# ScalarE seeds every attention bank with its bias, and four expert chunks are weighed ahead of the second norm

## Chip, cores and metric

One Trainium2 chip, one core of it. The metric is the device time of one execution in microseconds. Of several runs the median is given.

## What is computed

Sixteen sequences of 128 tokens with 128 features go through one layer. A norm, a cross attention with 16 heads of 8 features and an ALiBi-like bias that depends only on the head and on the distance, a residual; a second norm, then a mixture of 16 experts (the best 2 per token, with the probabilities as weights) beside a shared expert, and a second residual.

```python
def _L0_xattn_ref(q, k, v, Wq, bq, Wk, bk, Wv, bv, Wo, bo):
    Q = proj(q, Wq, bq); K = proj(k, Wk, bk); V = proj(v, Wv, bv)
    scores = jnp.einsum('bhid,bhjd->bhij', Q, K) / math.sqrt(DH)
    scores = scores + _alibi_bias(L, scores.dtype)[None]   # m[h] * softplus(1000 + |i - j|)
    attn = jax.nn.softmax(scores, axis=-1)
    x = jnp.einsum('bhij,bhjd->bhid', attn, V)
    return x.transpose(0, 2, 1, 3).reshape(B, L, D) @ Wo.T + bo

def _L0_ffn_ref(x, Wr, Wg, Wu, Wd, Sg, Su, Sd):
    shared = jax.nn.silu(xf @ Sg) * (xf @ Su) @ Sd
    probs = jax.nn.softmax(xf @ Wr, axis=-1)
    topk_p, topk_i = jax.lax.top_k(probs, K)
    ...
    y = jax.nn.silu(xf @ wg) * (xf @ wu) @ wd              # for each expert
    return acc + y * c[:, None]

x = x + _L0_xattn_ref(_layernorm(x), ctx_1024, ctx_1024, ...)
x = x + _L0_ffn_ref(_layernorm(x), ...)
```

## The kernel before

The kernel is written with one instruction list for each engine and semaphores between them; nothing is reordered, so the order in the text is the order of work. The sixteen sequences form eight groups of two (the two are the halves b = 0 and 1). After the first group's attention come seven steps f = 0 to 6 (`run_steps`). In step f the experts of group f run beside the attention of group a = f + 1, the query and key projections of p = f + 2 and the first norm of q = f + 3. A last part does the experts of group 7 alone.

Attention in a step (names of the functions in the code):

- `scores(a,b,g)`: four heads of group g into one of two banks ps_s; VectorE's `row_max` takes the maximum of each row. For g = 0 a matmul of the distances with the slopes adds a coarse bias first (line 379).
- `shift_T`, `shift_copy` and a transfer carry the maxima as two more rows into the stacks.
- `scores_T(a,b,g)`: the transposed scores with bias and shift into one of two banks ps_st; ScalarE's `exponential` reads them. Three of the eight banks of a step are not biased by matmuls but seeded: `seed_first` on ScalarE for (0,0), `seed` on VectorE for (1,0) and (1,1), copies of bias_T.
- `weigh_values`, `values_copy`, `values_T`, `row_sums`, `normalise`, `attention_T`, `attention_copy`, `project_out`, `residual1` for each half b.

Second norm: `norm2_stats` and `norm2_mean` on VectorE, `inverse_deviation2` on GpSimd, `norm2` (writes x2n) on ScalarE, `expert_in_T` on TensorE, then `x2_high` (x_hi, ScalarE) and `x2_low` (x_lo, VectorE).

Experts: nine chunks c = 0 to 8 of 128 hidden features, 8 being the shared expert. `up` (six matmuls), `tanh` on ScalarE, `gate` and `hidden` on VectorE. The router's weights go through `route` 0 to 6 to cw on VectorE, `weights_T` (line 502) and `weights_copy` to DRAM, and come back spread over the partitions as crep by four transfers, two for chunks 0 to 3 (s_crep[0]) and two for chunks 4 to 7 (s_crep[1]). GpSimd's `weigh_experts(f, pair)` multiplies two chunks of hid by crep, in the step after; `down` adds the chunk to ps_dn (line 554).

GpSimd's list in a step is: pairs 1, 2, 3 of group f - 1, `add_bo`, `copy_ctx`, `inverse_deviation1`, then `inverse_deviation2(a, 0)`, pair 0 of group f, `inverse_deviation2(a, 1)`. SyncE issues the transfers in one list, those of crep behind the two transfers of the query stack and the one that writes cw.

## Time and profile before

| what | value |
|---|---|
| median of 3 runs | 233.81 us (232.51 to 236.10) |
| the profiled execution | 234.2 us, of which the span is 232.4 us |
| TensorE busy (matmuls) | 214.3 us, 92% of the span |
| TensorE busy (weight loads) | 176.3 us, 76% |
| VectorE busy | 176.2 us, 76% |
| ScalarE busy | 118.9 us, 51% |
| GpSimd busy | 74.1 us, 32% |
| mean granted clock of TensorE | 0.992 of full |

Busy time of an engine is the union of its instructions. Matmuls are pipelined and their ends modelled, so TensorE's pace is read from start to start. In the rows below a line of a timeline has the start, the duration, the engine, the line of the kernel, the instruction with output and inputs, and in square brackets the idle time ahead of it with the instruction that ended it. Transfers are counted from issue to landing.

### The profile page before, as it was taken

How to read it: one execution, taken by the hardware profiler on the slowest of the kernel's cores; microseconds unless marked ns; L12 is line 12 of the kernel's file. 1: busy time of each engine (PE TensorE's matmuls, PEld its weight loads, DVE VectorE, ACT ScalarE, POOL GpSimd, SP SyncE). 2: the span in 40 equal slices, each digit the busy share in tenths (PEclk: the TensorE clock that was granted, in tenths of full speed). 3: DMA queues.
4: the chain of work that ended last, by engine and by line, in shares of the span. 5: the costliest groups of instructions: out<-in, count | busy, mean ns of one | idle time of the engine just before them, and what ended most of it. 6: DMA issues, size and time to landing. Idle time of an engine off the chain costs nothing.

```text
span 232.4 us, 6077 instructions
## 1 busy us (share of the span) xinstructions
PE 214.3 (92%) x1938; PEld 176.3 (76%) x1938; DVE 176.2 (76%) x612; ACT 118.9 (51%) x283; POOL 74.1 (32%) x178
## 2 busy tenths in 40 slices
PE   2979876979999999999999999999999999989995
PEld 2767454866888878977897779878897789868884
DVE  4589646895799769986799579967985797664891
ACT  8467546276344754374436643663457335763310
POOL 2520025000680139111941086106800590046000
PEclk9999999799999999999999999999999999999999
DMA  4564288134303280327032621434124600350000
GB/s 158 155 112 151 80 125 295 59 93 119 68 19 88 59 200 3 104 52 188 16 103 49 150 53 56 89 95 116 37 72 97 158 0 4 95 116 0 1 25 23
DMA packets 13079, 20.24 MB, mean 87 GB/s; under 512 B 2800, under 2 KB 9440, under 8 KB 12544
## 3 DMA queue, kind: packets, MB, share of 16 engines
q1 hardware_dynamic: 12624, 18.77, 32.2%
q10 hardware_dynamic: 432, 1.19, 1.5%
q8 instruction: 12, 0.20, 0.4%
q14 instruction: 11, 0.09, 0.1%
HBM read 16.03 MB, written 3.78 MB: 85 GB/s over the span
## 4 chain that ended last, share of the span: by engine, by line
PE 53%; issue 14%; DVE 13%; DMA 9%; POOL 4%; ACT 3%; SPq 2%; DVEq 0%; ACTq 0%; POOLq 0%
PE ps_up L526 10%; PE ps_m L554 8%; PE ps_pv L459 5%; PE ps_up L531 4%; PE ps_st L440 4%; DVE nmax L978 4%; DMA stacks_sb<-qk_dram 4%; PE ps_s L382 3%; PE ps_pv L466 3%; POOL hid L1325 2%; DVE tg L1082 2%; PE ps_m L481 2%; DMA wd_sb<-in_wd 2%; PE ps_up L323 2%; DMA qk_dram<-qk_parts 2%
## 5 line engine op out<-in xcount | busy, mean ns | idle before, releaser
L978 DVE TENSOR_REDUCE nmax<-ps_s 128x4 f32<-128x512 f32 x64 | 42.7, 683 | 2.7 <-PE ps_s L382 2.1
L750 ACT ACTIVATE probs<-ps_st 128x512 f32<-128x512 f32 x64 | 36.8, 591 | 11.1 <-PE ps_st L440 10.7
L802 ACT ACTIVATE th<-ps_up 128x256 f32<-128x256 f32 x72 | 27.7, 384 | 26.9 <-PE ps_up L531 26.3
L554 PE MATMUL ps_m<-wd_sb,hid 128*128 128x128 f32 x288 | 40.3, 278 | 0.2 <-DVE hid L1224 0.2
L1082 DVE SCALAR_TENSOR_TENSOR tg<-th,ps_up 128x256 f32<-128x256 f32 x72 | 29.8, 414 | 13.2 <-ACT th L802 12.7
L1325 POOL TENSOR_TENSOR hid<-hid,crep 128x256 f32<-128x256 f32 x54 | 37.7, 728 | 0.2 <-issue 0.2
L554 PEld LDWEIGHTS ps_m<-wd_sb,hid 128*128 128x128 f32 x288 | 36.2, 191 | 1.1 <-DVE hid L1224 0.4
L1088 DVE TENSOR_TENSOR hid<-tg,ps_up 128x256 f32<-128x256 f32 x72 | 29.7, 413 | 1.0
L526 PE MATMUL ps_up<-x_hi,wg_hi 128*128 128x256 f32 x72 | 26.3, 365 | 1.4 <-ACT x_hi L783 1.0
L1289 POOL TENSOR_TENSOR ve<-mv,eps_sb 128x1 f32<-128x1 f32 x16 | 3.0, 189 | 70.5 <-DVE mv L1029 70.5
L440 PE MATMUL ps_st<-stacks_sb 98*128 98x128 f16 x256 | 24.9, 220 | 0.7 <-DMA stacks_sb<-nmT 0.5
L1281 POOL TENSOR_TENSOR ve<-mv,eps_sb 128x2 f32<-128x2 f32 x8 | 1.5, 194 | 65.7 <-DVE mv L939 65.7
L440 PEld LDWEIGHTS ps_st<-stacks_sb 98*128 98x128 f16 x256 | 17.4, 97 | 5.9 <-issue 1.8
L382 PE MATMUL ps_s<-stacks_sb 96*128 96x128 f16 x256 | 20.9, 222 | 0.2 <-DVE nmax L978 0.2
L531 PE MATMUL ps_up<-x_lo,wg_hi 128*128 128x256 f32 x72 | 20.6, 286 | 0.0
L526 PE MATMUL ps_up<-x_hi,wu_lo 128*128 128x256 f32 x72 | 20.5, 285 | 0.0
L531 PE MATMUL ps_up<-x_lo,wu_hi 128*128 128x256 f32 x72 | 20.4, 284 | 0.0
L526 PE MATMUL ps_up<-x_hi,wu_hi 128*128 128x256 f32 x72 | 20.4, 283 | 0.0
L526 PE MATMUL ps_up<-x_hi,wg_lo 128*128 128x256 f32 x72 | 20.3, 282 | 0.0
L382 PEld LDWEIGHTS ps_s<-stacks_sb 96*128 96x128 f16 x256 | 17.4, 99 | 3.6 <-DVE nmax L978 0.9
L459 PE MATMUL ps_pv<-probs,v_aug 128*32 128x384 f32 (+1 forms) x256 | 17.1, 385 | 0.5 <-ACT probs L750 0.5
L526 PEld LDWEIGHTS ps_up<-x_hi,wg_hi 128*128 128x128 f32 x72 | 13.8, 192 | 4.5 <-issue 1.6
(148 smaller groups left out, 436.4 us busy)
## 6 DMA issues: line engine op xcount, KB each, us to landing
crep<-cw_dram SPq DMA_DIRECT2D x28, 256.0 KB, 4.6
stacks_sb<-qk_dram SPq DMA_DIRECT2D x32, 128.0 KB, 3.3
qk_dram<-qk_parts SPq DMA_DIRECT2D x16, 128.0 KB, 1.8
out_y<-x_all SPq DMA_DIRECT2D x8, 128.0 KB, 4.5
wg_sb<-in_wgT ACTq DMA_DIRECT2D x1, 576.0 KB, 3.4
wu_sb<-in_wuT ACTq DMA_DIRECT2D x1, 576.0 KB, 5.0
wd_sb<-in_wd SPq DMA_DIRECT2D x1, 576.0 KB, 4.3
x_all<-in_x SPq DMA_DIRECT2D x2, 256.0 KB, 4.2
```

The source lines that it names most:

```text
L382: last = mm(bank[:, o:o + P], qs[buf][0:ZROWS, h, b * P:(b + 1) * P], ks[buf][0:ZROWS, h, b * P:(b + 1) * P], start=(g > 0), stop=True, sk ...
L440: last = mm(bank[:, o:o + P], ks[buf][:, h, b * P:(b + 1) * P], qs[buf][:, h, b * P:(b + 1) * P], start=first, stop=True, skip_group_check ...
L459: last = mm(ps_pv[32 * c:32 * c + 32, r * 3 * P:(r * 3 + n) * P], v_aug[:, b, r, c, :], probs[:, b, h * P:(h + n) * P], start=True, stop=T ...
L526: mm(ps_up[c % 2][:, k, :], w[:, c, :], x2_hi[:], start=(k == 0 and n == 0), stop=False, skip_group_check=True)
L531: last = mm(ps_up[c % 2][:, k, :], hi[:, c, :], x2_lo[:], start=False, stop=True, skip_group_check=True)
L554: last = mm(ps_dn[:, b * P:(b + 1) * P], hid[:, buf, c, b * P:(b + 1) * P], wd_sb[:, c, :], start=(c == 0 and b == 0), stop=(c == SHARED), ...
L750: fn(probs[:, b, g * HG * P:(g + 1) * HG * P], scores_bank(a, g)[:], ACT.Exp).then_inc(exp_sb, 1)
L802: fn(th[:, c % 2, :], ps_up[c % 2][:, 0, :], ACT.Tanh, scale=0.5).then_inc(tanh_sb, 1)
L978: v.tensor_reduce(nmax[:, b, HG * g:HG * g + HG], ps_s[g % 2][:].rearrange("p (h j) -> p h j", h=HG), AX_X, ALU.max, negate=True).then_inc ...
L1082: v.scalar_tensor_tensor(out=tg[:, c % 2, :], in0=th[:, c % 2, :], scalar=1.0, in1=ps_up[c % 2][:, 0, :], op0=ALU.add, op1=ALU.mult).then_ ...
L1088: v.tensor_tensor(hid[:, buf, c, :], tg[:, c % 2, :], ps_up[c % 2][:, 1, :], ALU.mult).then_inc(hid_sb, 1)
L1325: g.tensor_tensor(hid[:, buf, c, :], hid[:, buf, c, :], crep[:, c, :], ALU.mult).then_inc(hc_sb, 1)
```

## The change

1. **Bias.** The bias matmul of `scores` is kept only for group 0. For the other groups ScalarE copies bias_T into ps_s[0] (`seed_scores`): for half 0 in the step before, between `values_copy(a,1)` and `attention_copy(a,1)`, for half 1 behind `x2_high`. The copies for (1,0) and (1,1) of the transposed scores move from VectorE to ScalarE, behind `weights_copy` and behind `tanh(f,5)` (`seed_second`).
2. **project_out(a,1)** moves from the end of a step to behind the first score matmuls of the next one.
3. **Chunks.** `down` of chunks 0 to 3 stands ahead of the third and fourth scores and of `expert_in_T` (before: 0 and 1), 4 and 5 behind it (before: 2). GpSimd weighs pair 0, then does `inverse_deviation2(a,0)`, weighs pair 1, then `inverse_deviation2(a,1)`.
4. **Order.** On ScalarE `norm2(a,0)` opens the next step and both `qk_high` stand between the two norms. On VectorE `qk_low`, `max_low`, `router_shift`, `norm1_stats`, `norm1_mean`, `norm1` and some `route` parts change places.
5. **Last part.** VectorE weighs chunks 4 and 5 of group 6 (before: 2 and 3), two chunks of `down` fewer stand among the ups.

```diff
@@ tensor: scores
-                else:
+                elif g > 0 or at_start(a):
                     pe.wait_ge(max_sb, n - 1)
-                if g == 0:
+                if g == 0 and not at_start(a):
+                    pe.wait_ge(seeds_sb, 2 * a - 1 + b)
+                elif g == 0:
                     mm(bank[:], dist16[:], slope_hi[:, 0:HG, :], start=True, stop=False, skip_group_check=True)
...
-                              start=(g > 0), stop=True, skip_group_check=True)
+                              start=(g > 0 and h == HG * g), stop=True, skip_group_check=True)
@@ tensor: step
                 scores(a, 0, 0, abuf)
+                project_out(f, 1)
                 scores(a, 0, 1, abuf)
                 if p is not None:
                     project_q(p)
                     project_k(p)
-                late_down(0)
-                late_down(1)
+                late_down(0, 1, 2, 3)
                 scores(a, 0, 2, abuf)
                 scores(a, 0, 3, abuf)
                 expert_in_T(f)
-                late_down(2)
+                late_down(4, 5)
                 up(f, 0)
                 up(f, 1)
...
                 up(f, 2)
-                late_down(3)
-                late_down(4)
                 scores(a, 1, 2, abuf)
                 scores(a, 1, 3, abuf)
                 up(f, 3)
-                late_down(5)
+                late_down(6)
                 scores_T(a, 0, 0, abuf)
                 scores_T(a, 0, 1, abuf, f=f)
-                late_down(6)
                 late_down(7)
@@ scalar
+            def seed_second(a, g):
+                act.wait_ge(exp_sb, 2 * NHG * a + NHG + g - 1)
+                fn(ps_st[(g + 1) % 2][:], bias_T[:, g, :], ACT.Copy).then_inc(seed1_sb, 1)
+
+            def seed_scores(a, b):
+                act.wait_ge(max_sb, 2 * NHG * a + (NHG - 1 if b else -1))
+                if isinstance(a, int) and a == 1 and b == 0:
+                    act.wait_ge(bias_sb, 2)
+                fn(ps_s[0][:], bias_T[:, 0, :], ACT.Copy).then_inc(seeds_sb, 1)
...
             def step(f, a, p, q, abuf):
+                norm2(f, 0)
+                if p is not None: qk_high(p, 1)
+                if p is not None: qk_high(p, 0)
                 norm2(f, 1)
-                if p is not None: qk_high(p, 1)
                 x2_high(f)
-                if p is not None: qk_high(p, 0)
+                seed_scores(a, 1)
                 tanh(f, 0)
...
                 weights_copy(f)
+                seed_second(a, 0)
                 exponential(a, 0, 3)
                 tanh(f, 5)
+                seed_second(a, 1)
                 exponential(a, 1, 0)
...
                 values_copy(a, 1)
+                if p is not None: seed_scores(p, 0)
                 attention_copy(a, 1)
                 if q is not None: x_T(q)
                 tanh(f, 8)
-                norm2(a, 0)
@@ vector: step
                 row_max(a, 0, 2)
+                if p is not None: qk_low(p, 1)
                 x2_low(f)
                 row_max(a, 0, 3)
                 max_high(a, 0)
+                if p is not None: qk_low(p, 0)
+                max_low(a, 0)
                 gate(f, 0)
-                max_low(a, 0)
                 hidden(f, 0, 1 - abuf)
-                if p is not None: qk_low(p, 1)
                 row_max(a, 1, 0)
-                if p is not None: qk_low(p, 0)
                 gate(f, 1)
                 row_max(a, 1, 1)
                 hidden(f, 1, 1 - abuf)
                 router_max(f)
-                row_max(a, 1, 2)
                 router_shift(f)
                 gate(f, 2)
                 hidden(f, 2, 1 - abuf)
+                row_max(a, 1, 2)
+                route(f, 0)
                 row_max(a, 1, 3)
                 max_high(a, 1)
-                route(f, 0)
+                route(f, 1)
                 max_low(a, 1)
-                route(f, 1)
                 route(f, 2)
@@ vector: second half
                 route(f, 4)
-                if q is not None: norm1_stats(q)
                 route(f, 5)
                 route(f, 6)
                 gate(f, 4)
+                if q is not None: norm1_stats(q)
+                hidden(f, 4, 1 - abuf)
                 if q is not None: norm1_mean(q)
-                hidden(f, 4, 1 - abuf)
-                seed(a, 0)
-                seed(a, 1)
                 gate(f, 5)
-                if q is not None: norm1(q)
                 hidden(f, 5, 1 - abuf)
                 if not at_start(f): residual2(f - 1)
+                if q is not None: norm1(q)
@@ gpsimd: step
                 if f is not None and not at_start(f):
-                    for pair in range(1, PAIRS):
+                    for pair in range(2, PAIRS):
                         weigh_experts(f - 1, pair, abuf)
...
                 if a is not None:
+                    if f is not None:
+                        weigh_experts(f, 0, 1 - abuf)
                     inverse_deviation2(a, 0)
                     if f is not None:
-                        weigh_experts(f, 0, 1 - abuf)
+                        weigh_experts(f, 1, 1 - abuf)
                     inverse_deviation2(a, 1)
```

## Rows read from the trace of the kernel before

**Rows 1.** Stretch of step 4: length, busy PE, PEld, DVE, ACT, POOL, clock, DMA, GB/s.
```profile
135.30:160.00 24.70, 24.19 (x232) 20.29 (x230) 20.50 (x74) 12.85 (x33) 9.81 (x23) 1.00 0.35 84
```
**Rows 2.** Timeline of TensorE, step f = 4.
```profile
134.95 0.49 PE L481 MATMUL ps_m<-wT,attnT 128*128 128x128 f32 x2
...
138.36 0.44 PE L487 MATMUL ps_st<-ident,x2n 128*128 128x128 f32 x2
...
139.43 0.38 PE L526 MATMUL ps_up<-x_hi,wg_hi 128*128 128x256 f32 x1 [0.18 <-ACT x_hi L783]
...
149.69 0.39 PE L502 MATMUL ps_pv<-ident,cw 128*16 128x128 f32 x2
```
**Rows 3.** Timeline of ScalarE, step f = 4.
```profile
137.82 0.49 ACT L776 ACTIVATE x2n<-x_all,nmr,rstd 128x128 f32 x1 [1.94 <-POOL nmr L1297]
...
140.45 0.38 ACT L802 ACTIVATE th<-ps_up 128x256 f32<-128x256 f32 x1 [0.79 <-PE ps_up L531]
...
152.80 0.60 ACT L763 ACTIVATE pv_sb<-ps_pv 128x512 f32<-128x512 f32 x1 [0.43 <-PE ps_pv L459]
```
**Rows 4.** Timeline of GpSimd, steps f = 4 and 5.
```profile
135.22 1.41 POOL L1325 TENSOR_TENSOR hid<-hid,crep 128x256 f32<-128x256 f32 x2
136.60 0.18 POOL L1289 TENSOR_TENSOR ve<-mv,eps_sb 128x1 f32<-128x1 f32 x1
...
137.64 4.17 POOL L1325 TENSOR_TENSOR hid<-hid,crep 128x256 f32<-128x256 f32 x6
...
158.73 0.19 POOL L1289 TENSOR_TENSOR ve<-mv,eps_sb 128x1 f32<-128x1 f32 x1 [7.44 <-DVE mv L1029]
...
159.89 1.42 POOL L1325 TENSOR_TENSOR hid<-hid,crep 128x256 f32<-128x256 f32 x2
```
**Rows 5.** Timeline of VectorE, step f = 4: gate 0.
```profile
141.07 0.41 DVE L1082 SCALAR_TENSOR_TENSOR tg<-th,ps_up 128x256 f32<-128x256 f32 x1
```
**Rows 6.** Chain of waits, step f = 4: start, time on the chain, what.
```profile
135.44 0.22 PE ps_s L379
```
**Rows 7.** Groups by line, whole span: count, busy us, mean ns, idle before.
```profile
L757 ACT ACTIVATE ps_st<-bias_T 128x512 f32<-128x512 f32 x7 | 4.2, 597 | 0.0
```
**Rows 8.** Transfers of crep for chunks 0 to 3, steps 0, 4: issue, time to landing.
```profile
L258 SPq DMA_DIRECT2D crep<-cw_dram x1: 606/606/606, 54.8 to 54.8; - x1
DMA to landing us min/median/max: 4.6/4.6/4.6
...
L258 SPq DMA_DIRECT2D crep<-cw_dram x2: 536/550/563, 153.5 to 154.2; - x2
DMA to landing us min/median/max: 3.6/3.8/4.0
```
**Rows 9.** Groups by line, VectorE, 141.07 to 149.69: busy, mean, idle before.
```profile
L961 DVE SCALAR_TENSOR_TENSOR qk_parts<-ps_st,bqk_sb,qk_parts 128x256 f16<-128x256 f32 x2 | 0.9, 470 | 0.0
...
L931 DVE BATCH_NORM_STATS2 stats<-x_all 128x6 f32 x2 | 0.5, 280 | 0.0
```
**Rows 10.** Transposes of the weights, steps 1, 5, 6; crep's issue and landing, step 1.
```profile
75.66 0.38 PE L502 MATMUL ps_pv<-ident,cw 128*16 128x128 f32 x2
...
173.66 0.39 PE L502 MATMUL ps_pv<-ident,cw 128*16 128x128 f32 x2
...
197.56 0.39 PE L502 MATMUL ps_pv<-ident,cw 128*16 128x128 f32 x2
...
L258 SPq DMA_DIRECT2D crep<-cw_dram x2: 502/534/566, 79.9 to 80.6; - x2
DMA to landing us min/median/max: 3.7/3.9/4.1
```
**Rows 11.** First step: timeline of ScalarE; a stretch, columns as in rows 1.
```profile
37.92 1.16 ACT L824 ACTIVATE wd_sb<-wd_sb 128x1152 f32<-128x1152 f32 x1 [1.39 <-DMA wd_sb<-in_wd]
...
40.80:41.50 0.70, 0.70 (x6) 0.70 (x5) 0.67 (x3) 0.00 (x0) 0.00 (x0) 0.57 0.02 6
```

More of the change, by code:

```diff
@@ L196, in xattn_moe_kernel @@
         bias_mm, bias_sb = sem("bias_mm"), sem("bias_sb")
-        seed0_sb, seed1_sb = sem("seed0_sb"), sem("seed1_sb")
+        seed0_sb, seed1_sb, seeds_sb = sem("seed0_sb"), sem("seed1_sb"), sem("seeds_sb")
         nmr2_sb, minus_sb, hv_sb = sem("nmr2_sb"), sem("minus_sb"), sem("hv_sb")
@@ L548, in down @@
                         pe.wait_ge(weighted_sb, c + 1)
-                    elif by_dve and 2 <= c < 2 + by_dve:
-                        pe.wait_ge(hv_sb, c - 1)
+                    elif by_dve and 4 <= c < 4 + by_dve:
+                        pe.wait_ge(hv_sb, c - 3)
                     else:
-                        pe.wait_ge(hc_sb, SHARED * f + c + 1 - by_dve)
+                        pe.wait_ge(hc_sb, SHARED * f + c + 1 - (by_dve if c > 4 else 0))
                     for b in range(NB):
@@ L594, in first @@
                 project_x(2)
-                project_out(0, 1)
             def step(f, a, p, q, abuf):
@@ L655, in second_half @@
                 if q is not None: project_x(q)
-                project_out(a, 1)
             pe.wait_ge(s_ident, 16)
@@ L681, in spread @@
                 last.then_inc(spread_mm, 1)
+            project_out(f, 1)
             keep_clock(6, ps_st[1][:, 0:P])
-            down(f - 1, (0, 1), 1 - last, f)
-            down(f - 1, (2, 3), 1 - last, by_dve=2)
+            down(f - 1, range(4), 1 - last, f)
+            down(f - 1, (4, 5), 1 - last, by_dve=2)
             expert_in_T(f)
@@ L691, in _ @@
             up(f, 2)
-            down(f - 1, (4,), 1 - last, by_dve=2)
             up(f, 3)
-            down(f - 1, (5,), 1 - last, by_dve=2)
+            down(f - 1, (6,), 1 - last, by_dve=2)
             up(f, 4)
-            down(f - 1, (6,), 1 - last, by_dve=2)
             weights_T_twice(f)
@@ L819, in first @@
                 values_copy(0, 1)
+                seed_scores(1, 0)
                 attention_copy(0, 1)
                 x_T(2)
-                norm2(0, 0)
                 act.wait_ge(s_wd, 16)
@@ L839, in step, with second_half @@
                 shift_copy(a, 1)
-                second_half(f, a, q)
-            def second_half(f, a, q):
+                second_half(f, a, p, q)
+            def second_half(f, a, p, q):
                 exponential(a, 0, 1)
@@ L898, in _ @@
             fn(select_r[:], select[:], ACT.Copy).then_inc(select_sb, 1)
+            norm2(f, 0)
             norm2(f, 1)
@@ L992, in bias_copy @@
                 v.tensor_copy(bias_T[:, g, :], ps_bias[g]).then_inc(bias_sb, 1)
-            def seed(a, g):
-                dve.wait_ge(exp_sb, 2 * NHG * a + NHG + g - 1)
-                v.tensor_copy(ps_st[(g + 1) % 2][:], bias_T[:, g, :]).then_inc(seed1_sb, 1)
             def row_sums(a, b):
@@ L1221, in weigh_late @@
             def weigh_late(c):
-                dve.wait_ge(s_crep[0], 32 * (f - 1) + 32)
+                dve.wait_ge(s_crep[1], 32 * (f - 1) + 32)
                 dve.wait_ge(hid_sb, NCH * (f - 1) + c + 1)
@@ L1227, in _ @@
             hidden(f - 1, 8, 1 - last)
-            weigh_late(2)
-            weigh_late(3)
+            weigh_late(4)
+            weigh_late(5)
             x2_low(f)
@@ L1362, in _ @@
             run_steps(pool, step)
-            for pair in range(2, PAIRS):
-                weigh_experts(NG - 2, pair, (NG - 2) % 2)
+            pool.wait_ge(s_crep[1], 32 * (NG - 2) + 32)
+            weigh_experts(NG - 2, PAIRS - 1, (NG - 2) % 2)
 def kernel(x, ctx_1024, L0_xattn_Wq, L0_xattn_bq, L0_xattn_Wk, L0_xattn_bk, L0_xattn_Wv, L0_xattn_bv, L0_xattn_Wo,
```

## Prediction

> **What bounds the kernel now.** I took the shares of the page first, then cut the span into stretches of one step each. In the stretch of step f = 4 TensorE is busy for 24.19 of 24.70 us with its clock at full, VectorE for 20.50, ScalarE for 12.85, GpSimd for 9.81 [rows 1]. Taken alone that says "TensorE bound". [...]
>
> So I went to the timeline of that step and added up start-to-start times of TensorE. The gaps in which the next instruction's start is later than the pace of its kind allows come to about 2.0 us: 0.3 before project_out (start 134.95, behind ScalarE's copy), 0.16 before expert_in_T (138.36), 0.35 before the first up (139.43, behind x_hi), 0.24 and 0.15 at the two shift transposes, 0.26 at the transpose of the weights (149.69), and smaller ones of about 0.1 behind ScalarE [rows 2]. Pure TensorE work is so 22.6 us of the 24.7.
>
> Then what each of those waits hangs on. expert_in_T hangs on x2n of batch half 1, which waits for GpSimd's inverse deviation [rows 3, 4]. GpSimd does nothing else before it but one pair of weighed chunks, 1.38 us from start to next start [rows 4]. The transpose of the weights hangs on VectorE, which from gate 0 (141.07) on has no gap of note up to cw [rows 5, 9].
>
> **Part by part.**
>
> *Bias by ScalarE.* A bias matmul holds the chain for 0.22 us [rows 6]; 16 stand in the kernel (eight groups of two), two remain in the part before the steps, 14 go: 14 x 0.22 = 3.1 us of TensorE. In their place ScalarE gets 14 copies of 128x512 and takes over VectorE's 14. The nearest row is its own copy of the same tile into the same kind of bank, 0.597 us [rows 7]. That is 4 x 0.6 = 2.4 us more for ScalarE a step. The two per step into the score bank fall in gaps: one ahead of attention_copy, where ScalarE waits for TensorE's transpose in any case, one behind x2_high in the 0.79 us wait for the first up [rows 3]. The two behind the exponentials push the exponentials after them by 0.55 us, up to values_copy, which waited 0.43 us for TensorE [rows 3]. What is left over is 0.1 us; I charge that a step. With the cover gone it would be 0.55. The Trainium skill ("ScalarE: Activation LUTs", Step-by-step: what each stage is for) says a ScalarE write to PSUM is faster than one to SBUF. The rows show no difference: 597 ns into PSUM [rows 7], 0.60 us for values_copy of the same size into SBUF [rows 3]. By the rule the copies would cost less, and the sum would be the same.
>
> *project_out a place later.* scores(a,0,0) fills the 0.3 us wait: seven times, 2.2 us of TensorE's waiting.
>
> *Three more chunks of down ahead of or beside expert_in_T.* No TensorE work is added. But the chunks have to be weighed: GpSimd now does pair 0, inverse deviation 0, pair 1, inverse deviation 1. Pair 0 waits for the first half of crep. Behind step 4 that was issued at 154.2 and landed 4.0 us later, at 158.2. Inverse deviation 0 started at 158.73, without waiting for crep, and pair 0 at 159.89 [rows 4, 8]. Now both inverse deviations stand behind it. With C for that landing: 0.1 to start, pair 1.38 (135.22 to 136.60), inverse deviation 1.16 (158.73 to 159.89), pair 1.38, inverse deviation 1.04 (136.60 to 137.64), 0.18 to x2n (137.82), 0.54 to expert_in_T (138.36): **C + 5.8** [rows 2, 3, 4]. From there x_hi allows the first up after 1.07 us (138.36 to 139.43), C + 6.85; but chunk 5 must be weighed and used before it: inverse deviation ends C + 5.06, two chunks 1.45, 0.07 of signal, 0.44 of matmul: **C + 7.0** for the first up. TensorE itself is there earlier. From project_out (134.95) to expert_in_T it had 3.25 us of work; now 0.44 less (the bias matmul, and scores(a,0,0) stand no longer between) and 0.89 more: 3.7. C lies 1.4 us ahead of project_out (158.2, and 134.95 plus a step), so TensorE is there at C + 5.1 and waits 0.7 us where it waited 0.16.
>
> *VectorE's new order.* Gate 0 can start 1.47 us after the first up (tanh at 140.45 takes 0.38, the up started at 139.43) [rows 2, 3]: C + 8.5. From gate 0 (141.07) to the transpose of the weights (149.69) were 8.62 us [rows 2, 5]. Out of this stretch go two qk_low (0.94 us busy), norm1_stats (0.56) and one max_low (about 0.3) [rows 9], less some 0.05 by which each overlaps its neighbour: 1.56 us; back come about 0.25 us, because gate and hidden, and the two router instructions, now stand back to back and each waits for the one before it. That leaves 7.3: **W = C + 15.8** for the transpose of the weights.
>
> *What closes.* From W the weights go out and come back: copy, write of cw, four reads. W to C was 8.5 us here (149.69 to 158.2) and 9.0 behind step 1 (75.66 to 80.6 + 4.1 = 84.7) [rows 2, 8, 10]; I take 8.8. Before, that loop had 1.7 us of slack on GpSimd (158.2 to 159.89). Now it is closed without slack: 15.8 + 8.8 = **24.6 us a step**. TensorE without this loop would need its 22.6 less 0.43 of bias, and about 1.2 us of remaining and new waits for other engines: 23.4. So the loop sets the pace, the 0.4 of bias and the 0.3 of project_out are given back as waits, and the charge of 0.1 on ScalarE is hidden too.
>
> *First step.* ScalarE's queue now has norm2(0,0), qk_high twice and norm2(0,1) behind the scaling of wd, which waits for its load until 37.92 [rows 11]; and three instructions of 0.4 us come before x2n of half 1, so the first up moves by 1.2 us. VectorE's shorter stretch (1.3) and the bias matmul fewer give as much back up to the weights: 0. The clock is granted at 0.57 of full (near 1.2 GHz) from 40.8 on [rows 11]; a longer wait may keep it there longer.
>
> *Sum.* First landing of crep 54.8 + 4.6 = 59.4 [rows 8]. W of step 1: 59.4 + 15.8 = 75.2, then 24.6 each, so 173.6 in step 5 and 198.2 in step 6. Before they were 75.66, 173.66 and 197.56 [rows 10]: even up to step 5, then **+0.65 us**, since step 6 took only 23.9 (fewer projections, no norm1) and the loop doesn't get shorter with it. Behind it ScalarE's 0.1. In the tail x2n comes 0.4 later (GpSimd weighs pair 1 before it), but two chunks fewer (0.88) stand among the ups, where VectorE is nearly as late as TensorE: -0.1. In all +0.7: the profiled execution's 234.2 us (span 232.4 and 1.8 around it) becomes 234.9. It lies 0.4 above the median of 233.81; against the median I say **234.5 us**.
>
> **Rivals.**
> - *Forecast: the loop through crep and GpSimd sets the step*, 24.3 to 25.0 us, 232.0 to 237 us. For it: the landing at 158.2 against 158.73. Against: VectorE's 7.3 us is worked out, not seen. 0.58.
> - *Partly open loop*, 24.0 to 24.3 us a step: 230 to 232. 0.12.
> - *TensorE sets the pace (faster)*: crep lands 1.2 us earlier against the step, or VectorE's stretch is 1.2 shorter. Then 3.1 of bias and 2.2 of project_out are won: 233.8 - 5.3 = 228.5. Decides from a loop below 23.5 us. For it: TensorE's 24.19 us of 24.70 [rows 1]. 0.12.
> - *The clock stays at half over more of the first step*: half speed over 3 us more costs 1.5, and the late first up then counts in part (1.0): 237. For it: the row at 0.57 [rows 11]. 0.08.
> - *VectorE's stretch isn't shortened (slower)*: if its row maxima now wait for score matmuls, the 1.56 us come back as idle time and the loop is 26 us, five times 1.4 over the forecast: 241. It decides from 0.8 us a step. For it: 4.2 us of VectorE's step are idle somewhere already [rows 1]. 0.10.
>
> The change does what it says in each of these; bias by matmul is never what ends last.
>
> **How the numbers follow.** What can be told from no change is 2%, 4.7 us. Faster by more: the TensorE rival, 0.12. Slower by more: VectorE's, 0.10. The rest 0.78. The range leaves these two out, and takes in the two near cases: 230 to 238.5. Its ends also hold the unknown terms: W to C between 8.5 and 9.0 (six times -0.3 to +0.2), and the ScalarE charge of 0 to 0.55 (+3 if nothing covers it).
>
> **What would show it.** Right: GpSimd's first weighed pair of a step starts within 0.2 us of crep's landing; from its start to the next step's is 24.6; x2n waits for GpSimd about 1 us longer; TensorE's waits before expert_in_T and the first up grow to about 1.2 us together, its wait before project_out gone; L379 with 2 matmuls left; W at 75.2, then every 24.6. Wrong: GpSimd idle between crep's landing and the pair, a step of 23.5, or VectorE idle between gate 0 and cw.

## The result, and the profile after

| | before | after |
|---|---|---|
| median of 4 runs | 234.95 us | 237.17 us (235.88 to 238.95) |
| ratio | | 1.0136, 95% interval 1.0091 to 1.0181 |
| the profiled execution, and its span | 234.2 us, 232.4 us | 235.88 us, 234.1 us |
| TensorE busy (matmuls), (weight loads) | 214.3, 176.3 us | 212.5, 175.8 us |
| VectorE, ScalarE, GpSimd busy | 176.2, 118.9, 74.1 us | 168.4, 132.3, 74.0 us |

The change makes the kernel 1.4% slower. That is inside the forecast's range (230 to 238.5 us), but more than the 0.3% that the sum gave (234.5 us). (The 233.81 us that it started from is the median of three of the four runs of before.) The range is wide, from 1.6% under the 233.81 us to 2.0% above, so that 237.17 lies in it says little by itself; the stretches of a step, below, say more. Medians here and below are over all runs of a kernel, while a ratio, always to the kernel before run beside it on the same chip, leaves out runs in the chip's slow state (over 1.5% above the fastest of their kernel) and so can lie under the ratio of the medians.

The page of the kernel after, the chain that ended last by engine and by line (before it read TensorE 53%, transfers 9%), and the group of GpSimd's weighing:

```profile
DMA 26%; PE 25%; DVE 19%; issue 9%; POOL 9%; ACT 7%; SPq 3%; DVEq 0%; ACTq 0%; POOLq 0%
...
L1329 POOL TENSOR_TENSOR hid<-hid,crep 128x256 f32<-128x256 f32 x54 | 37.9, 728 | 63.4 <-DMA crep<-cw_dram 63.0
```

The step of f = 4 between two transposes of the weights, after; columns as in [rows 1]. TensorE is busy for less of it, ScalarE for 2 us more, and it is no shorter:

```profile
126.26:151.02 24.76, 23.88 (x228) 20.23 (x228) 19.13 (x73) 14.90 (x37) 9.75 (x22) 1.00 0.35 83
```

GpSimd in that step, after, to be held against [rows 4]:

```profile
135.08 1.42 POOL L1329 TENSOR_TENSOR hid<-hid,crep 128x256 f32<-128x256 f32 x2 [6.60 <-DMA crep<-cw_dram]
136.46 0.20 POOL L1293 TENSOR_TENSOR ve<-mv,eps_sb 128x1 f32<-128x1 f32 x1
...
137.58 1.41 POOL L1329 TENSOR_TENSOR hid<-hid,crep 128x256 f32<-128x256 f32 x2
138.95 0.18 POOL L1293 TENSOR_TENSOR ve<-mv,eps_sb 128x1 f32<-128x1 f32 x1
...
159.63 1.41 POOL L1329 TENSOR_TENSOR hid<-hid,crep 128x256 f32<-128x256 f32 x2 [6.37 <-DMA crep<-cw_dram]
```

Before, GpSimd's first work of a step waited for VectorE's mv, the mean and variance of the second norm [rows 4]; now pair 0 waits for the landing of crep, in each of the seven steps, and starts 0.07 to 0.17 us behind it. TensorE in the same step, to be held against [rows 2] (L481, L487, L526, L502 there are L483, L489, L528, L504 here):

```profile
136.21 0.49 PE L483 MATMUL ps_m<-wT,attnT 128*128 128x128 f32 x2
...
140.72 0.44 PE L489 MATMUL ps_st<-ident,x2n 128*128 128x128 f32 x2 [0.52 <-ACT x2n L782]
...
141.92 0.36 PE L528 MATMUL ps_up<-x_hi,wg_hi 128*128 128x256 f32 x1
...
151.02 0.39 PE L504 MATMUL ps_pv<-ident,cw 128*16 128x128 f32 x2 [0.18 <-DVE cw L1081]
```

**A table for all that follows.** I cut a step at four starts on TensorE: the transpose of the weights (W), the project_out of half 1 (PO), expert_in_T (eT), the first up. The four stretches below are those of the step that holds f = 4; they repeat in the others within some tenths. The last two columns are the start of the first W and the six steps from it to the W of f = 6. All are differences of starts in the timeline of TensorE.

| kernel | W to PO | PO to eT | eT to up | up to W | step | first W | six steps |
|---|---|---|---|---|---|---|---|
| before | 9.95 | 3.41 | 1.07 | 10.26 | 24.69 | 51.16 | 146.40 |
| after | 9.95 | 4.51 | 1.20 | 9.10 | 24.76 | 51.52 | 148.06 |
| chunks_only | 9.95 | 4.14 | 1.16 | 10.03 | 25.28 | 51.57 | 152.11 |
| chunks_back | 10.07 | 3.43 | 1.07 | 9.91 | 24.48 | 54.32 | 146.36 |
| bias_only | 9.94 | 3.42 | 1.07 | 10.25 | 24.68 | 51.37 | 147.83 |
| order_only | 10.46 | 3.46 | 1.07 | 9.84 | 24.83 | 53.91 | 147.96 |
| after_delay | 9.94 | 5.94 | 1.21 | 9.10 | 26.19 | 52.00 | 157.53 |
| before_delay | 9.94 | 3.42 | 1.06 | 10.26 | 24.68 | 50.57 | 149.24 |
| pair1_behind | 9.95 | 3.34 | 1.20 | 9.62 | 24.11 | 52.09 | 143.93 |
| after_first | 9.94 | 4.62 | 1.21 | 9.09 | 24.86 | 49.16 | 147.38 |
| before_first | 9.96 | 3.41 | 1.07 | 10.25 | 24.69 | 49.63 | 146.35 |
| pair1_first | 9.95 | 3.34 | 1.20 | 9.59 | 24.08 | 48.86 | 143.99 |
| pair1_tail | 9.94 | 3.33 | 1.21 | 9.58 | 24.06 | 49.43 | 144.32 |
| pair1_tail_mm | 10.18 | 3.34 | 1.15 | 9.58 | 24.25 | 49.07 | 144.72 |

So the 1.7 us between the two profiled executions are 0.36 before the first W, 1.66 in the six steps, and 0.3 given back in the last part (W to the end of the span 34.5 instead of 34.8). Each row is one profiled execution.

### The profile page after: what moved, and what is told of

It reads as the page before. It is cut to its first block, busy times and chain, and to the rows that moved or that the text cites. A ratio compares the mean times of both kernels' runs of the same rounds, so it can differ in the third digit from the quotient of the medians.

```text
span 234.1 us, 6068 instructions
## 1 busy us (share of the span) xinstructions
PE 212.5 (91%) x1924; PEld 175.8 (75%) x1924; DVE 168.4 (72%) x598; ACT 132.3 (57%) x311; POOL 74.0 (32%) x178
## 3 DMA queue, kind: packets, MB, share of 16 engines
HBM read 16.03 MB, written 3.78 MB: 85 GB/s over the span
## 4 chain that ended last, share of the span: by engine, by line
DMA 26%; PE 25%; DVE 19%; issue 9%; POOL 9%; ACT 7%; SPq 3%; DVEq 0%; ACTq 0%; POOLq 0%
DMA crep<-cw_dram 11%; DVE nmax L989 8%; DMA cw_dram<-cwT 7%; POOL hid L1329 6%; PE ps_up L528 5%; PE ps_m L556 5%; DVE tg L1088 4%; DMA stacks_sb<-qk_dram 4%; DVE hid L1094 3%; ACT x2n L782 2%; PE ps_up L533 2%; PE ps_up L323 2%; DMA wd_sb<-in_wd 2%; SPq L258 2%; DMA qk_dram<-qk_parts 1%
## 5 line engine op out<-in xcount | busy, mean ns | idle before, releaser
L746 ACT ACTIVATE probs<-ps_st 128x512 f32<-128x512 f32 x64 | 36.6, 588 | 8.5 <-PE ps_st L442 8.1
L556 PE MATMUL ps_m<-wd_sb,hid 128*128 128x128 f32 x288 | 40.8, 282 | 0.2 <-DVE x_all L1023 0.2
L528 PE MATMUL ps_up<-x_hi,wg_hi 128*128 128x256 f32 x72 | 26.5, 368 | 1.0 <-DVE hid L1094 0.6
L384 PE MATMUL ps_s<-stacks_sb 96*128 96x128 f16 x256 | 22.4, 222 | 0.8 <-DVE nmax L989 0.6
L442 PEld LDWEIGHTS ps_st<-stacks_sb 98*128 98x128 f16 x256 | 17.9, 97 | 4.7 <-issue 1.4
L528 PE MATMUL ps_up<-x_hi,wu_lo 128*128 128x256 f32 x72 | 20.6, 286 | 0.0
L528 PE MATMUL ps_up<-x_hi,wu_hi 128*128 128x256 f32 x72 | 20.5, 285 | 0.0
L528 PE MATMUL ps_up<-x_hi,wg_lo 128*128 128x256 f32 x72 | 20.5, 284 | 0.0
L384 PEld LDWEIGHTS ps_s<-stacks_sb 96*128 96x128 f16 x256 | 16.7, 99 | 3.7 <-DVE nmax L989 1.7
L782 ACT ACTIVATE x2n<-x_all,nmr,rstd 128x128 f32<-128x128 f32 (+1 forms) x16 | 7.9, 491 | 15.4 <-POOL nmr L1301 15.4
L528 PEld LDWEIGHTS ps_up<-x_hi,wg_hi 128*128 128x128 f32 x72 | 13.9, 193 | 3.5 <-DVE hid L1094 1.2
```

The source lines that it names most:

```text
L384: last = mm(bank[:, o:o + P], qs[buf][0:ZROWS, h, b * P:(b + 1) * P], ks[buf][0:ZROWS, h, b * P:(b + 1) * P], start=(g > 0 and h == HG * g ...
L442: last = mm(bank[:, o:o + P], ks[buf][:, h, b * P:(b + 1) * P], qs[buf][:, h, b * P:(b + 1) * P], start=first, stop=True, skip_group_check ...
L528: mm(ps_up[c % 2][:, k, :], w[:, c, :], x2_hi[:], start=(k == 0 and n == 0), stop=False, skip_group_check=True)
L556: last = mm(ps_dn[:, b * P:(b + 1) * P], hid[:, buf, c, b * P:(b + 1) * P], wd_sb[:, c, :], start=(c == 0 and b == 0), stop=(c == SHARED), ...
L746: fn(probs[:, b, g * HG * P:(g + 1) * HG * P], scores_bank(a, g)[:], ACT.Exp).then_inc(exp_sb, 1)
```

## The experiments

### Which part costs: the chunks, the biases, the order

*chunks_only* is the kernel before with parts 3 and 5 of the change alone, *chunks_back* the kernel after without them. The core of the edit that leads from after to chunks_back:

```diff
-                late_down(0, 1, 2, 3)
+                late_down(0)
+                late_down(1)
...
-                late_down(4, 5)
+                late_down(2)
...
@@ gpsimd: step
+                    inverse_deviation2(a, 0)
                     weigh_experts(f, 0, 1 - abuf)
-                    inverse_deviation2(a, 0)
-                    weigh_experts(f, 1, 1 - abuf)
                     inverse_deviation2(a, 1)
```

Expected of chunks_only:

> The kernel before with the third part of the change alone (order of down on TensorE, order of pairs and inverse deviations on GpSimd, last part). Loop theory: GpSimd's loop is closed, but VectorE's stretch from gate 0 to the transposed weights still takes 8.6 us, so a step is 7.0 + 1.5 + 8.6 + 8.8 = 25.9 us, 1.3 to 1.5 more than before, 8 us in all. ScalarE theory: within 1 us of the kernel before, since no work is added to ScalarE.

Measured: 239.48 us, ratio 1.0239 (1.0199 to 1.0278). The six steps took 5.7 us more than before, most of the 8 expected. Some 0.9 of it is not the loop's: in the step that ends with the W of f = 5 (26.55 us) TensorE's clock was at half for a while (granted 0.61 from 174 to 178 us), and up to W took 10.89 us instead of about 10.0. GpSimd's pair starts 8.4 us behind W (127.44 to 135.83), and W follows 16.9 behind it (152.72): the longer stretch of VectorE, not shortened here, stands in the loop. So the loop is there, and it is the shorter way from up to W (9.10 instead of 10.03 us) that keeps the step at 24.76 in the kernel after. That stretch is shortened by parts 1, 2 and 4 together; no run has part 3 with only one of them.

Expected of chunks_back:

> The changed kernel with its third part undone: TensorE's down of chunks 0, 1 ahead of expert_in_T, 2 behind it, 3, 4 behind up(2), 5 behind up(3), 6, 7 ahead of shift_T, and GpSimd's inverse deviation 0, pair 0, inverse deviation 1, pairs 1 to 3, with the last part to match. Everything else as changed. Loop theory (crep's landing, two pairs and two inverse deviations on GpSimd, x2n, first up, VectorE's stretch, transposed weights, crep's landing): the loop is open again, x2n comes about 1.1 us earlier in a step, and TensorE's own work (9.4 us from the first up to the transposed weights, 9.75 from there to the end of project_x, 4.8 to the first up) sets the step: about 24.0 us, 3 to 4 us less than the kernel before in all. ScalarE theory (the 2.4 us of copies a step cost time): no faster than the kernel before, since all copies are still on ScalarE.

Measured: 235.15 us, ratio 1.0015 (0.9972 to 1.0059). Its six steps are 1.7 us shorter than the kernel after's (146.36, 148.06), so the chunks do cost. (The ratios stand 1.2% apart, but that of the kernel after has its runs with a long stretch of half clock in it, and this one has not.) The 3 to 4 us under the kernel before are not there: six steps take 146.36 us, before 146.40. With the loop open (crep lands 0.8 to 1.5 us before GpSimd takes pair 0 in the six steps), 14 bias matmuls gone and the wait before project_out filled, nothing is gained in the sum; the step of the table is 0.2 shorter, the one after it 0.5 longer. That is where my expectation fell.

*bias_only*: the kernel before, with ScalarE's copies of the biases and the bias matmuls taken out.

> The kernel before with the first part alone: bias copies on ScalarE, 14 bias matmuls and VectorE's 14 copies gone. Loop theory: the bias matmul stands in no stretch that sets the step (the first lies in front of the wait for x2n, the second beside VectorE's work), so 0 to 1 us less than the kernel before. TensorE theory (its 98% busy time bounds the step): 3.1 us less. ScalarE theory: 1 to 3 us more.

Measured: 235.91 us, ratio 1.0075 (1.0045 to 1.0106): slower, where the loop theory had 0 to 1 us less. In number this is the ScalarE theory's 1 to 3 us more, but the trace doesn't show ScalarE's copies as the cause. Project_out to expert_in_T takes 3.42 us, with 0.22 us of matmul less in it than before (3.41). In TensorE's timeline of bias_only the time is now a wait:

```profile
139.17 0.44 PE L489 MATMUL ps_st<-ident,x2n 128*128 128x128 f32 x2 [0.23 <-ACT x2n L788]
```

The 1.4 us that the six steps lose lie in two of them, of 25.52 and 24.93 us (24.80 and 23.97 before). In both an issue of SyncE, of a transfer of the key parts, took 1.5 us instead of 0.46, and the transfer of the maxima stands behind it in the queue. Timeline of SyncE's queue, step 2 of bias_only, and TensorE's wait for it:

```profile
93.95 1.51 SPq L223 DMA_DIRECT2D qk_dram<-qk_parts  x1
95.64 0.36 SPq L226 DMA_DIRECT2D qk_dram<-qk_parts  x1
96.06 0.74 SPq L248 DMA_DIRECT2D stacks_sb<-nmT  x1
...
98.12 0.40 PE L442 MATMUL ps_st<-stacks_sb 98*128 98x128 f16 x4 [0.96 <-DMA stacks_sb<-nmT]
```

Why that issue is long in these two steps (1.51 and 1.58 us) I don't know. In the other 13 traces it never took more than 0.78 us, in those of the kernels with the same copies on ScalarE neither. Whether it was long in the other 11 runs of bias_only, whose median is about the time of the traced one, is not shown.

*order_only*: the kernel before with part 4 alone (the copies for (1,0) and (1,1) stay on VectorE, ahead of gate 5).

> The kernel before with VectorE's new order alone, and with it both qk_high between the norms on ScalarE (VectorE still copies its two biases, behind norm1_mean). Loop theory: VectorE's stretch from gate 0 to the transposed weights shrinks from 8.6 to 7.3 us; TensorE's 9.6 us of work from the first up to there then bounds, so 0.4 to 0.5 us a step are won, 2.5 to 3 us in all. ScalarE theory says nothing of it: 0.

Measured: 237.55 us, ratio 1.0102 (1.0056 to 1.0148). The 2.5 to 3 us to be won are not there: six steps take 147.96 us, before 146.40. First up to W is 0.42 shorter (9.84), but W to project_out 0.51 longer (10.46): the copies on VectorE are late for the transposed scores, and the timeline of TensorE has the wait.

```profile
130.42 0.40 PE L440 MATMUL ps_st<-stacks_sb 98*128 98x128 f16 x4 [0.35 <-DVE ps_st L997]
```

So part 4 needs part 1's two copies on ScalarE. The other loss is ahead of the first W, at 53.91 instead of 51.16; it comes back below.

### Is the loop through crep what ends last?

One more transfer of 8 KB between cw's landing in DRAM and the reads of crep, waited for by SyncE:

```diff
                 sp.wait_ge(s_cwd, 16 * f + 16)
+                sp.dma_start(scratch[f], ident[0:E, :]).then_inc(s_scr, 16)
+                sp.wait_ge(s_scr, 16 * f + 16)
                 n = E // 4
```

> The kernel after; SyncE issues one more transfer (8 KB from SBUF to DRAM) between the landing of cw in DRAM and the reads of crep, and waits for it; D, some 2 us, is added to each W-to-C. D is read from the trace: weights' transpose to GpSimd's pair 0 less 8.8 us. Loop theory: each step is longer by D (24.75 + D), 6 or 7 times, so 12 to 15 us in all for D = 2. Norm-chain or TensorE theory (the loop is not what ends last in after): crep has slack, and the time rises by less than D in all.

Measured, in one run: 246.58 us. From W to the pair it was 10.0 to 11.0 us in the six steps where it had been 8.6 to 9.2, 1.6 more on average; the six steps together rose by 9.5 (148.06 to 157.53), which is 6 x 1.6. GpSimd in step 4 of after_delay:

```profile
141.92 1.41 POOL L1333 TENSOR_TENSOR hid<-hid,crep 128x256 f32<-128x256 f32 x2 [8.03 <-DMA crep<-cw_dram]
```

> The kernel before with the same extra transfer as in after_delay, where it lengthened the weights' transpose to GpSimd's pair by 1.6 us on average and each step by as much (the transpose in step 6 at 209.5 instead of 199.6). Loop theory: the kernel before has 1.7 us between crep's landing and GpSimd's pair 0 and uses them up: steps longer by 0 to 0.5 us, the transpose of the weights in step 6 at 198 to 200 (197.56 before), time 234 to 237. If before were bound by the same loop: 207 and 244.

Measured, in one run: 236.42 us, six steps 149.24, 2.8 more than before; in step 4 nothing (24.68), in others up to 1.2. The slack between crep's landing and pair 0 in the kernel before is not 1.7 us everywhere: it is 1.6 and 1.7 us in two of the six steps and 1.2 to 1.3 in the other four, and in before_delay it is used up wherever crep landed later than 10.2 us behind W. The same transfer costs 9.5 us in the kernel after and 2.8 before. So in the kernel after the way from W to crep's landing is on what sets the step, and before it is not. That is shown.

### Why an open loop gives nothing: the norm's chain

The theory that I formed on the traces of the first four experiments: from project_out of half 1 on, the residual, its statistics, the inverse deviation, x2n and expert_in_T follow each other through VectorE, GpSimd and ScalarE, 3.4 us whatever TensorE does meanwhile. TensorE has nearly as much work in it, so it looks busy. What is taken from that work becomes a wait (bias_only's 0.23 us). What is put ahead of inverse deviation 1 on GpSimd (pair 1, 1.37 us) makes it 4.5: in the kernel after mv is ready 1.48 us behind project_out, and the deviation starts at 2.74. *pair1_behind* is the kernel after with pair 1 behind that deviation, and with it two chunks fewer ahead of expert_in_T on TensorE, since they need pair 1:

```diff
@@ tensor: step
-                late_down(0, 1, 2, 3)
+                late_down(0, 1)
...
-                late_down(4, 5)
+                late_down(2, 3)
...
                 up(f, 2)
+                late_down(4, 5)
@@ gpsimd: step
                     inverse_deviation2(a, 0)
+                    inverse_deviation2(a, 1)
                     weigh_experts(f, 1, 1 - abuf)
-                    inverse_deviation2(a, 1)
```

> The kernel after, with GpSimd's list in the order pair 0, inverse deviation 0, inverse deviation 1, pair 1, and TensorE's chunks 0 and 1 ahead of the third scores, 2 and 3 behind expert_in_T, 4 and 5 behind up(2). Norm-chain theory (formed on the traces of the first four experiments): from project_out(1) to expert_in_T a step needs 3.4 us whatever TensorE does in it, because the residual, the statistics, the inverse deviation and x2n follow each other; in the kernel after it is 4.5 because pair 1 stands in that chain. With pair 1 behind it 3.4 to 3.5 again. The other stretches stay: 9.95 from the transpose of the weights to project_out, 1.1 to 1.3 to the first up, and 9.1 to 9.4 from there to the weights (9.1 in after, plus what two more chunks push). Step 23.6 to 24.1 us instead of 24.75; the loop through crep needs 23.4 and is open. Profile 235.9 less 4 to 6, so 230 to 232 us, some 2% under the kernel before's neighbour. Loop theory as in the forecast: 15.8 less the 1.4 of pair 1 plus 8.8, 23.2, so not what sets the step either: the two agree on faster, but only the norm chain gives project_out to expert_in_T 3.4 and the rest unchanged. TensorE theory (its own work sets the step): it does the same work as with all chunks back in place, so 24.4 to 24.5 a step and 234 us.

Measured: project_out to expert_in_T 3.34, the rest as told, the step 24.11 instead of 24.76, six steps 143.93: 4.1 under the kernel after and 2.5 under before. The step is at the upper end of what was expected, and TensorE's theory (24.4 to 24.5) is out. No run moves pair 1 alone, so that TensorE's two chunks were not what held expert_in_T in the kernel after rests on its wait of 0.52 us for x2n, quoted above. GpSimd in step 4 of a later kernel with the same list (pair1_tail): now the second deviation waits for VectorE's mv, not for a pair.

```profile
131.00 1.41 POOL L1336 TENSOR_TENSOR hid<-hid,crep 128x256 f32<-128x256 f32 x2 [6.44 <-DMA crep<-cw_dram]
132.37 0.19 POOL L1300 TENSOR_TENSOR ve<-mv,eps_sb 128x1 f32<-128x1 f32 x1
...
133.74 0.19 POOL L1300 TENSOR_TENSOR ve<-mv,eps_sb 128x1 f32<-128x1 f32 x1 [0.21 <-DVE mv L1041]
...
134.79 2.10 POOL L1336 TENSOR_TENSOR hid<-hid,crep 128x256 f32<-128x256 f32 x3
```

But the loop through crep is not far away. Pair 0 still starts with crep's landing, and GpSimd is idle ahead of the second deviation for only 0 to 0.3 us in the six steps of pair1_behind. In pair1_tail it is later than mv allows in three of the six, and where crep landed late (9.52 us behind the W at 97.51) project_out to expert_in_T took 3.78 us and the step 24.73. The two chains are nearly level now, so a shorter norm chain alone would win little.

The whole kernel took 236.01 us in the median, ratio 0.999 (0.9935 to 1.0044), not the 230 to 232 I expected. Two things took the rest back: the last part, where chunks 2 and 3 still stood ahead of expert_in_T and waited for the pair that was now late (project_out to expert_in_T 5.70 us instead of 3.66), and the first step.

### The first step and TensorE's clock

In the profiled executions of before, after and the first experiments the clock is at half (1.2 of 2.4 GHz) in a stretch of the first step. Windows of before, after, chunks_back and after_first, columns as in [rows 1]:

```profile
38.00:42.00 4.00, 2.40 (x15) 1.99 (x16) 1.81 (x5) 2.81 (x6) 1.33 (x5) 0.86 0.46 154
42.00:46.00 4.00, 4.00 (x29) 3.31 (x29) 3.35 (x9) 0.80 (x3) 0.00 (x0) 0.71 0.17 50
```

```profile
38.00:42.00 4.00, 1.70 (x13) 1.12 (x11) 2.11 (x5) 3.24 (x7) 1.58 (x6) 0.91 0.65 192
42.00:46.00 4.00, 4.00 (x28) 3.73 (x28) 3.07 (x9) 1.03 (x3) 0.00 (x0) 0.66 0.17 51
```

```profile
38.00:42.00 4.00, 1.39 (x11) 0.65 (x9) 1.55 (x4) 3.16 (x7) 1.63 (x6) 0.72 0.56 186
42.00:46.00 4.00, 4.00 (x22) 3.59 (x22) 3.07 (x9) 1.15 (x4) 0.00 (x0) 0.50 0.24 73
46.00:50.00 4.00, 4.00 (x22) 3.91 (x23) 2.38 (x8) 1.28 (x4) 0.00 (x0) 0.50 0.28 68
50.00:54.00 4.00, 4.00 (x25) 3.22 (x24) 3.43 (x20) 1.73 (x4) 0.00 (x0) 0.57 0.00 0
```

```profile
38.00:42.00 4.00, 3.16 (x29) 2.44 (x28) 2.99 (x9) 3.62 (x8) 1.48 (x5) 1.00 0.51 167
42.00:46.00 4.00, 3.67 (x33) 3.16 (x33) 3.90 (x11) 1.81 (x7) 0.00 (x0) 1.00 0.48 118
```

In the kernel after TensorE is busy for 1.70 us of the first window instead of 2.40. In chunks_back, whose first step is that of the kernel after, the half clock then lasted past 50 us, and the first W came at 54.32: 2.8 us later than in the kernel after. TensorE was busy all through the windows at .50. So one and the same first step can have a short stretch or a long one, and lengths between: summed from the granted clocks of the windows, half clock lasted 3.4 us in after, 6.8 in pair1_behind, 10.2 in order_only and 13.7 in chunks_back, with mean granted clocks of .993, .985, .978 and .971 over the whole run. For the runs without a trace only that mean is known. I take .98 or less as a long stretch; it doesn't say where in the run it lay (chunks_only had .986 from two short ones, the second far behind the first step). It was so in 17 of 34 timed runs of the four kernels with both qk_high between the norms of the first step (after 2 of 4, chunks_back 5 of 12, order_only 3 of 6, pair1_behind 7 of 12), in 2 of 18 of chunks_only and bias_only, and in 2 of 80 of the kernel before. The kernel after took 235.9 and 236.0 us in the two runs at .993, 238.3 and 239.0 in the two at .978 and .971.

The first step alone changed back, and wd scaled later:

```diff
                 norm2(f, 0)
+                if at_start(f): norm2(f, 1)
                 if p is not None: qk_high(p, 1)
+                if at_start(f): x2_high(f)
                 if p is not None: qk_high(p, 0)
-                norm2(f, 1)
-                x2_high(f)
+                if not at_start(f):
+                    norm2(f, 1)
+                    x2_high(f)
                 seed_scores(a, 1)
+                if at_start(f):
+                    act.wait_ge(s_wd, 16)
+                    fn(wd_sb[:], wd_sb[:], ACT.Copy, scale=0.5).then_inc(wd_half, 1)
```

(The scaling leaves its old place ahead of the step, and on VectorE x2_low goes ahead of the first qk_low in that step.) *after_first* is the kernel after with it, *pair1_first* pair1_behind with it, *before_first* the kernel before with only the scaling moved.

> The kernel after with the first step alone changed as in pair1_first. First-step theory: 1.0 to 1.3 us less in the profile (the transpose of the first weights at 50.3 instead of 51.5, steps of 24.75 unchanged), and in the median 1.5 to 2.4 less (235 instead of 237.2), because runs with a long stretch at half clock become rare. Rival (the clock's long stretch has nothing to do with the order of this step): the share of runs with a mean granted clock of .98 or less stays near one half.

Measured: 234.01 us, ratio 0.9969 (0.993 to 1.0008); first W at 49.16, 2.4 earlier instead of 1.2, since the half clock is gone altogether from this first step. One run of 12 at .98 or less, so the rival is out. Steps nearly as in the kernel after (six of them 147.38 us against 148.06).

> The kernel before, with only the scaling of wd moved behind the second qk_high of the first step. First-step theory: x2n of half 1 waits for GpSimd alone, expert_in_T 3.1 us behind project_out(1) as in after_first (3.96 in before), the transpose of the first weights 0.7 to 1.5 us earlier than 51.16, the steps behind it unchanged (24.5, 24.8, 24.5, 24.7, 24.0, 23.9). Median 0.7 to 1.5 us less than before. Rival (the first step of before is set by the clock or a load): no difference above 0.3 us.

Measured: 233.37 us, ratio 0.9954 (0.9923 to 0.9984), first W at 49.63. The late load of wd, read in [rows 11], with the scaling of 1.16 us behind it, cost the profiled kernel before 1.5 us: 0.9 of it is the way from project_out to expert_in_T (3.05 instead of 3.96), and 0.7 that from the first up to W (10.00 instead of 10.73), where the clock now stayed at full, as it did in all 12 runs (mean granted .999 or more).

> As pair1_behind, and in the first step alone ScalarE does both norms ahead of the two qk_high, x2_high between these, and scales wd behind the copy into the score bank; VectorE does x_lo ahead of the first qk_low. First-step theory: expert_in_T comes 3.4 to 3.5 us behind project_out also there (4.57 in after), the first up about 1.2 us earlier (40.1 to 40.3), and the stretch at half clock starts after less idle time and is short in nearly every run; so 1.0 to 1.3 us under pair1_behind in the profile, and another 0.5 to 1.2 in the median, since the long stretches at half clock cost about 2.5 us and fell in 10 of 22 runs of kernels with both qk_high between the norms, in 3 of 41 of the others. 229 to 231 us. Rival (the load of wd or the landing of crep sets the first step): no more than 0.3 us under pair1_behind.

Measured: 232.03 us, ratio 0.994 (0.9899 to 0.9981), one long stretch in 12 runs. The span is 229.4 instead of pair1_behind's 232.7 (first W 48.86 instead of 52.09), and the median gained 4.0, more than the 1.5 to 2.5 expected: I had counted the idle time and the long stretches, not that the short one would go too.

### A version that beats both, and what the biases are worth in it

*pair1_tail* is pair1_first with the last part mended:

```diff
-            down(f - 1, range(4), 1 - last, f)
+            down(f - 1, (0, 1), 1 - last, f)
             down(f - 1, (4, 5), 1 - last, by_dve=2)
             expert_in_T(f)
...
             up(f, 1)
+            down(f - 1, (2, 3), 1 - last)
             up(f, 2)
```

> As pair1_first, and in the last part chunks 2 and 3 stand behind up(1) instead of ahead of expert_in_T. In pair1_first project_out to expert_in_T took 5.6 us in the last part (202.92 to 208.50), because chunks 2 and 3 wait there for GpSimd's pair 1, which now runs behind the inverse deviation (it ended at 205.42). Norm-chain theory: 3.3 to 3.5 us in the last part too, so the first up 2.1 to 2.3 us earlier; behind it VectorE's gates and the router set the pace, and two chunks (0.9 us) that now stand among the ups cost at most 0.3. Profile 229.4 span less 1.8 to 2.2, median 229.8 to 230.4. Rival (the last part is set by another wait, the load of the weights' selection or residual): less than 0.5 us gained.

Measured: **229.81 us, ratio 0.9797 (0.9753 to 0.984)**. Project_out to expert_in_T in the last part is 3.51, and from the last W to the end of the span it takes 34.6 us where pair1_first took 36.6: the 2.0 expected. The two spans differ by 1.1 only (228.3, 229.4), since in this execution the first W came 0.6 later (project_out already at 35.94 instead of 35.36) and the six steps took 0.3 more.

> As pair1_tail, with the bias of the two score banks of group 0 added by a matmul again in every step (14 matmuls of 0.22 us on the chain) instead of ScalarE's seed_scores. TensorE now sets the stretch from the first up to the weights (9.6 us against VectorE's 9.1), so there the matmul costs its 0.22; the one of half 0 stands ahead of project_out, where 0.1 of the wait for attnT is free, and costs 0.12. Norm-chain theory: a step 24.35 to 24.45 instead of 24.05, 1.7 to 2.4 us in all, 231.5 to 232.2 us. Rival, as in the pair before and bias_only, where taking the same matmuls away brought nothing: VectorE's chain hides it and the time stays at 229.8 to 230.4.

Measured: 230.73 us, ratio 0.9843 (0.9799 to 0.9887), the profiled execution 230.13 against 230.11. The 1.7 to 2.4 us expected are not there; since the two intervals overlap, the medians' 0.9 us can't be told from the rival's nothing. W to project_out grew by 0.1 to 0.2 in five of the seven places and not in the last two. But up to W stayed at 9.58, and my 0.22 there is wrong: in pair1_tail TensorE waits 0.20 for VectorE at the first shift transpose, and with the matmul back that wait is gone. Timelines of TensorE, pair1_tail, then pair1_tail_mm:

```profile
139.04 0.23 PE L393 MATMUL ps_pv<-ident,nsplit 128*32 128x128 f16 x1 [0.20 <-DVE nsplit L1005]
```

```profile
137.89 0.39 PE L379 MATMUL ps_s<-slope_hi,dist 128*128 128x512 f16 x1
...
138.69 0.23 PE L391 MATMUL ps_pv<-ident,nsplit 128*32 128x128 f16 x1
```

Both shift transposes (L393, L391) lie 2.3 us behind the first up. The bias matmuls of the score banks, 3.1 us of TensorE in the sum of the forecast, are worth between nothing and 0.9 us here.

## Why the prediction was right, and where it was not

- **The loop, right.** Pair 0 starts at the landing of crep in every step; in step 4 crep lands 8.66 us behind W (taken: 8.8) and the pair starts at 8.82. Pair to expert_in_T is 5.64 (forecast 5.7), expert_in_T to first up 1.20 (1.2). L381, which was L379, has 2 matmuls left. Of the signs that were to show it, the one on TensorE's waits is met by half: it waits 0.52 us before expert_in_T, but not before the first up, where its own two transposes and eight matmuls of down fill the time. And x2n waits for GpSimd twice, 1.00 and 1.20 us, where it waited once, 1.94, not 1 us longer in one wait. after_delay and before_delay show that the loop sets the step of the kernel after and not that of before.
- **Its length, 0.15 short.** First up to gate 0 took 1.70 us (141.92 to 143.62, the line below), not 1.5, since max_low and the second qk_low now stand ahead of gate 0; gate 0 to W 7.40, not 7.3. So 15.94 from pair to W against 15.7, 0.1 of it won back by the earlier landing, and a mean step of 24.76 up to the W of step 5 instead of 24.6. The term that was mis-sized is VectorE's stretch.

```profile
143.62 0.41 DVE L1088 SCALAR_TENSOR_TENSOR tg<-th,ps_up 128x256 f32<-128x256 f32 x1
```

- **First step, "0", wrong, and the largest miss in the sum.** The first up moved by 0.9 (40.44 to 41.33), near the 1.2 forecast. What the sum gave back was too much: the first W came 0.36 later, and crep landed 8.74 us behind it instead of 8.23. So the first landing, from which the whole sum counts, was at 60.3 and not at 59.4. The W of f = 6 came at 199.58, forecast 198.2: of these 1.4 us 0.9 are that landing, and 0.5 the longer steps.
- **The clock.** It was priced as a rival with a chance of 0.08, at 237 us; it came in 2 of 4 runs, at 2.3 to 3.0 us each, and it lifts the median to 237.17. The two profiled executions, both with the short stretch, stand 0.7% apart, and the forecast said 0.3% of them; what the ratio has beyond that, up to 1.4%, goes with the long stretches. That the median is inside the range it owes to the width that the range has for this and the other near cases.
- **Tail, -0.1.** It gave back 0.3.
- **The rival "TensorE sets the pace", 228.5: its price was wrong.** I took 3.1 us of bias matmuls and 2.2 of waiting at project_out as time that an open loop would win. chunks_back opened the loop and won neither. Project_out starts 0.05 us behind ScalarE's attnT in the kernel before and in the kernel after, and in both 9.95 us behind W, so filling the wait ahead of it moved nothing. The waits that I had listed in [rows 2] are not separate losses on TensorE's account: they are ends of chains through other engines that run beside its work, and work taken out of such a stretch comes back as a longer wait at its end. That this rival had a small chance (0.12) doesn't make the 228.5 right.
- **"VectorE's stretch isn't shortened", 241:** it was shortened (up to W 9.10 instead of 10.26). chunks_only, where it was not, took 239.5.
- **ScalarE's copies.** The two rows that the prediction compares (597 ns and 0.60 us) differ in what is read too: the copy of bias_T reads SBUF and writes PSUM, values_copy the other way round. So they don't test what a write alone costs.

The Trainium skill ("Perfetto Trace Analysis", Optimization Strategies) advises, where the matmul engine waits for others, to work on the engines that block the critical path. The runs agree: what moved the step was GpSimd's order with the chunks that hang on it (0.65 us a step), not less work on TensorE (none in bias_only and chunks_back).

What stays open: why the same first step has a short stretch of half clock in one run and a long one in the next, why single issues of SyncE take 1 us longer, which chain sets the 9.95 us from W to project_out that nearly all kernels share (no run tried to shorten it), and whether the ScalarE biases bring the 0.9 us between the last two kernels or nothing.

## What to carry to other kernels

Cut a step at the places where one engine waits for another, and ask of each stretch which chain ends it; an engine that is 98% busy in a stretch may still be waiting at its end, and work taken out of it then buys nothing. An instruction that is placed in the queue of a lightly used engine is free only if no short operation of a chain stands behind it: here two chunks weighed ahead of an inverse deviation made its chain 1.2 us longer and the step 0.65; behind it they cost that chain nothing. And a transfer that had 1.2 to 1.7 us of slack is part of the step as soon as something that the next step needs is queued behind its landing.

## What the runs showed of the hardware

- TensorE was at half clock in the same kernel's first step for about 3.4 us (after: granted .91 and .66 in two windows of 4 us) or for about 13.7 (chunks_back, whose first step is the same: .72, .50, .50, .57), in the latter while it was busy for all of 42 to 54 us.
- Before the clock fell, TensorE had been busy for 1.39 to 2.40 us of the window from 38 to 42, with one idle gap of 1.1 us (before) to 2.1 us (after_delay). Where the order of the first step was mended (after_first, before_first and the three pair1 kernels with it), it was busy for 3.16 to 3.36 us, with no gap above 0.5 us, and the clock stayed at 1.00. One trace goes against a simple rule: before_delay had 2.21 us and a gap of 1.1, as before, and its clock stayed at 1.00.
- The longer stretches went with a first W 2.4 and 2.8 us later (53.91 in order_only, 54.32 in chunks_back, against 51.52 in after).
- An issue of the same transfer on SyncE took 0.46 us in most steps, and 1.51 and 1.58 us in two of bias_only.
